# Eight experts by gated tokens, a new order of VectorE's work, ten turns for the table, and four unread products a turn

## The edit

The table's maxima are spread over ten turns of layer 0's attention (8 to 17), and the gather runs beside the last fourteen. In layer 1's attention VectorE's `weights` and `shifted_scores` are cut in two each and interleaved, two small steps change places, and TensorE makes four f16 products of 128x128 by 128x512 into a bank part that nobody reads, in each turn with a live e. The experts are written anew: each gate is spread over 128 partitions by an f16 product of a high and a low part with a selecting matrix, VectorE multiplies the tokens by it, and TensorE sums the eight products of the expert matrices with the gated tokens in one PSUM bank; the two best are found by `max` and `match_replace` without indices, the norm's last step is on GpSimd, and the loops are unrolled. Lines that the diff removes in `experts` are left out, as they stand in the kernel above, and so are the new declarations of its semaphores.

```diff
@@ -54,6 +54,7 @@
 LIST = GRPS * KEEP
 SLOT_BITS = 17
 BATCH = 8
+GATHER_FROM = 18
 NOWHERE = 1 << 24
 
 
@@ -861,11 +862,10 @@
 
     TS, BUFS = 4, 4
     PIECES = SLOTS // 128 // TS
-    EACH = PIECES // NCH
-
-    def __init__(self, nc, ctx, t, table):
-        assert not (self.EACH % self.BUFS or self.PIECES % NCH)
-        self.t, self.table = t, table
+
+    def __init__(self, nc, ctx, t, table, turns):
+        assert not self.PIECES % self.BUFS
+        self.t, self.table, self.steps = t, table, turns * Attention.STEPS
         self.loaded = [ctx.enter_context(nc.semaphore(f"slots_loaded_{k}")) for k in range(self.BUFS)]
         self.reduced = ctx.enter_context(nc.semaphore("slots_reduced"))
 
@@ -886,8 +886,8 @@
             pool.wait_ge(self.loaded[k], self.PIECES // self.BUFS * 16)
 
     def dve(self, dve, turn, s):
-        steps = 2 * KT
-        for n in range(turn * self.EACH + s * self.EACH // steps, turn * self.EACH + (s + 1) * self.EACH // steps):
+        at = turn * Attention.STEPS + s
+        for n in range(self.PIECES * at // self.steps, self.PIECES * (at + 1) // self.steps):
             k = n % self.BUFS
             dve.wait_ge(self.loaded[k], (n // self.BUFS + 1) * 16)
             dve.tensor_reduce(self.t["t_edge"][:, n * self.TS:(n + 1) * self.TS],
@@ -1230,6 +1230,7 @@
     share = sb("share", [128, QT * HEADS, BS])
     sm = sb("sm", [128, 2, 6, QT * HEADS])
     av = sb("av", [128, QT, QT, BS])
+    filler = sb("filler", [128, CH], F16)
     qb, kb, vb = t["M"][:, 1, :], t["O"][:, 0, :], t["O"][:, 1, :]
     four = t["S"][:, :, :].rearrange("p a (b n) -> p (a b) n", b=2)
     sbk, avb, pjb = four[:, 3, :], four[:, :, 0:128], four[:, 0, :]
@@ -1277,6 +1278,9 @@
             if live(g):
                 ln.pe_var(pe, g)
             if live(e):
+                pe.wait_ge(av_taken, e)
+                for _ in range(4):
+                    pe.matmul(four[:, 1, :], filler[:, 0:128], filler[:, :], start=True, stop=True)
                 pe.wait_ge(mixed, e + 1)
                 pe.wait_ge(added, e)
                 pe.wait_ge(s_taken, min(e + 2, GROUPS))
@@ -1300,9 +1304,8 @@
     def _(dve):
         score, mixing = Steps(dve, scores_own), Steps(dve, mix_own)
 
-        def shifted_scores(s):
+        def read_scores(s):
             small = sm[:, s % 2, :, :]
-            c3 = sc[:, s % 2, :, :, :].rearrange("p k h c -> p (k h) c")
             s4 = sbk.rearrange("p (k h c) -> p k h c", k=QT, h=HEADS)
             at = s % GPI * QT
             dve.wait_ge(s_ready, s + 1)
@@ -1312,6 +1315,10 @@
                                                 ALU.mult, ALU.add)
             score.inc(last)
             dve.tensor_reduce(small[:, 0, :], sbk.rearrange("p (t c) -> p t c", c=BS), AX.X, ALU.add).then_inc(s_taken, 1)
+
+        def shift_scores(s):
+            small = sm[:, s % 2, :, :]
+            c3 = sc[:, s % 2, :, :, :].rearrange("p k h c -> p (k h) c")
             dve.wait_ge(s_taken, s + 1)
             score.sync()
             score.inc(dve.tensor_scalar(small[:, 0, :], small[:, 0, :], SCALE / BS, 1.0, ALU.mult, ALU.add))
@@ -1319,14 +1326,12 @@
             score.sync()
             score.inc(dve.tensor_tensor(small[:, 1, :], small[:, 1, :], small[:, 0, :], ALU.max))
             score.sync()
-            score.inc(dve.tensor_tensor(c3, c3, wide(small[:, 1, :]), ALU.subtract))
-            score.sync()
-            dve.tensor_tensor(small[:, 2, :], small[:, 0, :], small[:, 1, :], ALU.subtract).then_inc(shifted, 1)
-
-        def weights(e):
+            score.inc(dve.tensor_tensor(small[:, 2, :], small[:, 0, :], small[:, 1, :], ALU.subtract))
+            dve.tensor_tensor(c3, c3, wide(small[:, 1, :]), ALU.subtract).then_inc(shifted, 1)
+
+        def normalised_weights(e):
             small = sm[:, e % 2, :, :]
             c3 = sc[:, e % 2, :, :, :].rearrange("p k h c -> p (k h) c")
-            m3 = mix[:, :].rearrange("p (t c) -> p t c", c=BS)
             dve.wait_ge(exped, e * 2 + 2)
             mixing.inc(dve.tensor_reduce(small[:, 3, :], c3, AX.X, ALU.add))
             mixing.sync()
@@ -1336,7 +1341,10 @@
             mixing.sync()
             dve.scalar_tensor_tensor(small[:, 5, :], small[:, 2, :], 1.0 / BS, small[:, 4, :], ALU.mult, ALU.mult) \
                .then_inc(node, 1)
-            mixing.inc(dve.tensor_tensor(m3, c3, wide(small[:, 4, :]), ALU.mult))
+            mixing.inc(dve.tensor_tensor(mix[:, :].rearrange("p (t c) -> p t c", c=BS), c3, wide(small[:, 4, :]), ALU.mult))
+
+        def mixed_weights(e):
+            m3 = mix[:, :].rearrange("p (t c) -> p t c", c=BS)
             dve.wait_ge(spread, e + 1)
             mixing.sync()
             mixing.inc(dve.tensor_tensor(m3, m3, share[:, :, :], ALU.add))
@@ -1349,9 +1357,13 @@
             if g == 0:
                 ln.dve_center(dve, 0, 0)
             if live(e):
-                weights(e)
+                normalised_weights(e)
             if live(s):
-                shifted_scores(s)
+                read_scores(s)
+            if live(e):
+                mixed_weights(e)
+            if live(s):
+                shift_scores(s)
             if live(f):
                 dve.wait_ge(v_ready, f + 1)
                 if f > 2:
@@ -1369,6 +1381,7 @@
     @block.gpsimd
     def _(pool):
         made = t["l1_made"]
+        pool.memset(filler[:, :], 1.0)
         pool.memset(t["avg"][:, :], 1.0 / C).then_inc(made, 1)
         pool.memset(t["eps"][:, :], TOK_EPS).then_inc(made, 1)
         pool.memset(kexp[:, :, :, :, :], 0.0).then_inc(made, 1)
@@ -1424,196 +1437,231 @@
...
+    LOW = 32
+    ROWS = LOW + EXPERTS
+    G_SCALE = 4096.0
+    PLACES = 4
...
+    gates = sb("gates", [128, QT, ROWS])
+    gt = sb("gt", [EXPERTS, 2, CH])
+    parts = sb("gate_parts", [128, 2, CH], F16)
+    pick = sb("pick", [128, EXPERTS, C], F16)
+    pick_one = sb("pick_one", [ROWS, EXPERTS])
+    gx = sb("gated_x", [128, PLACES, CH])
+    xh3 = sb("xh", [128, 3, CH])
     y = sb("y", [128, 2, CH])
     gate_scratch = sb("gate", [128, 1])
+    rbk, gtb, yb = t["M"][:, 1, :], t["O"][:, 0, :], t["O"][:, 1, :]
+    wide_banks = t["S"][:, :, :].rearrange("p a (b n) -> p (a b) n", b=2)
     img = out.rearrange("b c n -> c b n")
     block = ctx.enter_context(nc.Block())
+    TURNS = range(GROUPS + 2)
     @block.tensor
     def _(pe):
+        def spread_gate(m, x):
+            n = m * EXPERTS + x
+            if n >= PLACES:
+                pe.wait_ge(scaled, n - PLACES + 1)
+            pe.matmul(wide_banks[:, x % PLACES, :], pick[:, x, :], parts[:, m % 2, :], start=True, stop=True) \
+              .then_inc(wide_ready, 1)
+        ln.pe_mean(pe, 0)
+        for g in TURNS:
+            f, m = g - 1, g - 2
             if live(f):
                 pe.wait_ge(ln.normed, f + 1)
                 pe.wait_ge(r_taken, f)
                 for k in range(QT):
+                    last = pe.matmul(rbk[:, k * EXPERTS:(k + 1) * EXPERTS], xh3[:, f % 3, k * 128:(k + 1) * 128],
                                      t["rw"][:, :], start=True, stop=True)
                 last.then_inc(r_ready, 1)
+            if live(m):
+                pe.wait_ge(summed, m)
+                pe.wait_ge(gt_taken, m + 1)
+                pe.matmul(yb, t["eb"][:, :], gt[:, m % 2, :], start=True, stop=False)
+                for x in range(EXPERTS):
+                    n = m * EXPERTS + x
+                    pe.wait_ge(scaled, n + 1)
+                    last = pe.matmul(yb, t["ew"][:, x, :], gx[:, n % PLACES, :], start=False, stop=(x == EXPERTS - 1))
+                    last.then_inc(multiplied, 1)
+                    if x + PLACES < EXPERTS:
+                        spread_gate(m, x + PLACES)
+                    if x == 0 and live(g):
+                        ln.pe_var(pe, g)
+                    if x == 4 and live(f):
+                        pe.wait_ge(gated, f + 1)
+                        for k in range(QT):
+                            last = pe.transpose(gtb[0:ROWS, k * 128:(k + 1) * 128], gates[:, k, :], t["ident"][:, :])
+                        last.then_inc(gt_ready, 1)
+                    if x == 5 and live(g + 1):
+                        ln.pe_mean(pe, g + 1)
+            else:
+                if live(g):
+                    ln.pe_var(pe, g)
+                if live(f):
+                    pe.wait_ge(gated, f + 1)
+                    for k in range(QT):
+                        last = pe.transpose(gtb[0:ROWS, k * 128:(k + 1) * 128], gates[:, k, :], t["ident"][:, :])
+                    last.then_inc(gt_ready, 1)
+                if live(g + 1):
+                    ln.pe_mean(pe, g + 1)
             if live(f):
+                pe.wait_ge(split, f + 1)
+                if f == 0:
+                    pe.wait_ge(made, 3)
+                for x in range(PLACES):
+                    spread_gate(f, x)
     @block.scalar
     def _(act):
         load_exp_and_ln(nc, act)
+        for g in TURNS:
+            f, m = g - 1, g - 2
```

(144 more changed lines are left out.)

78 lines of the change are left out of this document (removed).

## The program it belongs to

```python
# layer 0: full attention over 4096 positions, 4 heads of 32, batch 4
qkv = einsum('oc,bchw->bohw', qkv_w, group_norm(x)) + qkv_b
attn = softmax(einsum('bhid,bhjd->bhij', q, k) * d ** -0.5)
x = x + (proj_w @ einsum('bhij,bhjd->bhid', attn, v) + proj_b)
# layer 1: attention inside blocks of 32 tokens and their mean, with a bias and a gate from 4194304 edges
t = to_tokens(x)
scores = einsum('bnqhd,bnkhd->bnqkh', q, k) * hd ** -0.5 + w_bias     # k, v: 32 tokens and their mean
probs = softmax(where(mask == 0, -1e9, scores), axis=3)
t = t + einsum('bnqkh,bnkhd->bnqhd', probs + gate, v) @ proj_w + proj_b
# layer 1: eight experts, the two best of each token
x = layer_norm(t)
router_probs = softmax(x @ router_w + router_b)
top_p, top_i = top_k(router_probs, 2)
top_p = top_p / sum(top_p)
expert_out = einsum('bnd,edc->bnec', x, expert_w) + expert_b
t = t + einsum('bnk,bnkc->bnc', top_p, take_along_axis(expert_out, top_i))
```

## Where the time went without the edit

| what | before |
|---|---|
| time, median of 3 (lowest, highest) | 5269.86 us (5267.77, 5274.21) |
| time of the profiled execution, its span | 5272.55 us, 5270.7 us |
| PE, DVE, ACT, POOL busy | 4525.9 us, 4245.9 us, 2467.9 us, 2037.1 us |
| mean granted clock of TensorE | 0.971 |
| table's maxima (L893), first and last start | 1498.8 us, 2474.0 us |
| gather (L1064), first and last start | 2481.5 us, 4017.3 us |
| layer 1's attention, its output (L1367), first and last start, 32 times | 4373.5 us, 4738.7 us |
| experts, their output (L1580), first and last start, 32 times | 4770.6 us, 5267.3 us |

### One profiled run, no edit

The page is one execution under the profiler, slowest core; times in us unless marked ns, Lnnn a source line. Parts: engine busy times, 40 slices in busy tenths (PEclk is TensorE's granted clock), DMA queues, the critical chain, the costliest instruction groups (busy, mean ns, idle before and its releaser), DMA issues. The chain is left out here.

```text
span 5270.7 us, 139626 instructions
## 1 busy us (share of the span) xinstructions
PE 4525.9 (86%) x58178; PEld 1950.4 (37%) x58178; DVE 4245.9 (81%) x8678; ACT 2467.9 (47%) x2691; POOL 2037.1 (39%) x2342
## 2 busy tenths in 40 slices
PE   0006999999999999999999999999999987778888
PEld 0001344444433333333444444444444424433443
DVE  9997777877788888888777777778777717778988
ACT  0000455555555555555555555555555565541111
POOL 3206666666621111112666666666667002220000
PEclk9997899999999999999999999999999998879999
DMA  9901000000022222222000000000001010000000
GB/s 386 422 22 52 15 16 16 18 19 18 22 67 84 86 85 84 85 84 67 19 19 20 20 18 16 16 11 11 11 13 24 6 56 24 2 2 14 16 16 18
DMA packets 156202, 263.83 MB, mean 50 GB/s; under 512 B 77176, under 2 KB 103680, under 8 KB 142848
## 3 DMA queue, kind: packets, MB, share of 16 engines
q1 hardware_dynamic: 70912, 118.52, 6.7%
q0 software_dynamic: 74224, 69.66, 5.3%
q10 hardware_dynamic: 10512, 67.44, 3.1%
HBM read 144.87 MB, written 85.26 MB: 44 GB/s over the span
## 5 line engine op out<-in xcount | busy, mean ns | idle before, releaser
L373 DVE TENSOR_REDUCE mx<-M 128x1 f32<-128x512 f32 x4096 | 2701.9, 687 | 627.5 <-PE M L86 600.5
L244 ACT ACTIVATE probs<-S 128x1024 f32<-128x1024 f32 x2048 | 2097.9, 1024 | 1660.5 <-PE S L86 1648.6
L86 PE MATMUL M<-k_stack,q_stack 96*32 96x512 f16 x16384 | 1746.5, 387 | 54.5 <-DVE mx L373 34.9
L86 PE MATMUL S<-q_stack,k_stack 97*32 97x512 f16 x16384 | 1310.5, 379 | 8.2 <-PEq L1681 6.9
L1064 POOL DMA_INDIRECT gval<-in_edge_values,gidx x1024 | 971.1, 948 | 342.7 <-issue 342.7
L304 PE MATMUL O<-probs,v 128*32 128x512 f32 x8192 | 1090.1, 593 | 0.6 <-ACT o_sums L232 0.3
L315 PE MATMUL O<-probs,ones 128*32 128x512 f32 x8192 | 1090.0, 592 | 0.0
L86 PEld LDWEIGHTS M<-k_stack,q_stack 96*32 96x32 f16 x16384 | 507.9, 94 | 1013.4 <-DVE mx L373 635.6
L86 PEld LDWEIGHTS S<-q_stack,k_stack 97*32 97x32 f16 x16384 | 514.0, 97 | 818.1 <-issue 575.7
L838 POOL DMA_INDIRECT slot_table<-ev,idx x640 | 625.0, 977 | 240.5 <-issue 240.5
L634 PE MATMUL M<-mv,gmat 128*128 128x8 f32 x2 | 0.6, 356 | 406.6 <-DVE mv L611 406.6
(11 more groups left out here) (186 smaller groups left out, 3060.8 us busy)
## 6 DMA issues: line engine op xcount, KB each, us to landing
slot_table<-edge_zero ACTq DMA_DIRECT2D x64, 1024.0 KB, 20.2
edge_rc<-in_edges SPq DMA_DIRECT2D x32, 1024.0 KB, 10.3
list<-slot_table POOLq DMA_DIRECT2D x128, 256.0 KB, 3.3
slots<-slot_table POOLq DMA_DIRECT2D x128, 256.0 KB, 3.3
gval<-in_edge_values,gidx POOLq DMA_INDIRECT x1024
x_norm<-in_x SPq DMA_DIRECT2D x62, 256.0 KB
k_stack<-stage SPq DMA_DIRECT2D x384, 32.0 KB
q_stack<-stage SPq DMA_DIRECT2D x384, 32.0 KB
```

The source lines that it names most:

```text
L86: last = pe.matmul(out[r:r + D, :], stationary[:, r:r + D], moving, **flags)
L244: act.activation(t["probs"][:, (g * self.STEPS + s) % PROBS, :], t["S"][:, s % 2, :], ACT.Exp, scale=SCALE) \
L373: dve.reduce_max(t["mx8"][:, block % 2, row, kc:kc + 1], bank, AX.X).then_inc(self.m_taken, 1)
```

## Forecast, written ahead of the run

Each stage was bounded differently: layer 0's attention by TensorE, the old experts by a VectorE chain. Savings of 15 (layer 0), 35 (layer 1's attention) and 52 us (experts) sum to 102 us, giving 5168 us, range 5115 to 5208.

## On the chip

| | before | after |
|---|---|---|
| time, median (lowest, highest) | 5271.36 us (5267.77, 5274.21) | 5133.43 us (5130.93, 5137.99) |
| span of the profiled execution | 5270.7 us | 5136.4 us |
| PE, DVE, ACT, POOL busy | 4525.9, 4245.9, 2467.9, 2037.1 us | 4503.9, 4043.2, 2486.7, 2074.9 us |
| layer 0's last output (VectorE's last addition) | 4326.2 us | 4317.0 us |
| layer 1's attention, first and last output | 4373.5, 4738.7 us | 4364.6, 4667.7 us |

A forecast was written before the change was run, and what follows sets the result against it.

The forecast's parts named there:

- Experts: In the experts: a turn falls from 16.0 to about 14.4 us, TensorE near 13.1 plus about 1 us stall; 52 us saved.
- Layer 1's attention: In layer 1's attention: hidden GpSimd wait, attention product 0.9 us earlier and raised clock save 1.1 us a turn, 35 in all.
- the clock: In layer 1's attention: four unread products should raise the granted clock from about 0.84; no separate size given.
- Layer 0: In layer 0's attention: the same 256 reductions over ten turns collide less, giving back about 15 of 56 us excess.
- The gather: On GpSimd beside layer 0's attention: starts two turns later, its reserve shrinks from 244.8 to about 15 us, just fits.
- The foreseen dangers: Gather misses layer 0's attention end by 60 us, experts' handshakes stretch their turn to 18 us: 5300 us; slower, chance 0.02.

## Review

### Why the prediction was right, and where its terms were off

The prediction was 5168 us, range 5115 to 5208, from three gains of 15, 35 and 52 us; measured were 5133.4 us. Its direction and range held; the whole gain was a third larger than its sum, with two terms too small and one too large.

The main cause of the gain is two stages whose turns were chains through VectorE. The experts' turn fell from 16.02 to 13.85 us, 67.5 us over 31 intervals, and layer 1's attention from 11.78 to 9.78 us, 62.1 us. That the experts' part comes from their new computation is shown: with the old experts put back alone, without loops, the turn was 16.05 us and the kernel 5201.7 us. In the new computation VectorE is busy 8.9 us a turn instead of 14.6, with eight scalings of 0.68 us in the place of 32 scaled sums, while TensorE does the adding; TensorE is now the busier engine, 93% of the time. How much of the 2.2 us is the scalings' and how much the shorter choice of the two best experts' is not taken apart. Putting the norm's last step on GpSimd was no gain by itself: with the old experts it made the turn 0.9 us longer.

Experts, foreseen as 14.4 us a turn and 52 us, because TensorE needs 13.1 us and waits about 1 us behind the low parts of the gates. The mechanism was right: TensorE became the bound, and this wait was the one that was left. The sizes were off by a little each. The two numbers give 14.1 and not 14.4 us. With the low parts made after the last scalings a full turn was 12.8 us and TensorE was busy throughout, so its own work is 12.8 us, not 13.1; the wait cost 1.2 us, for a full turn of 14.0 us, and the shorter last turns bring the mean to 13.85. VectorE, foreseen at 11.5 us, needed 8.9, which did not matter. Before the first output 4.4 us were lost, for which the prediction had no term; net the stage gave 63 and not 52 us. That loss is not the new experts' own: with the same experts and the table's maxima over eight turns this way took 32.0 instead of 36.3 us, with the clock at 0.72 instead of 0.63.

Layer 1's attention, foreseen as 1.1 us a turn, 35 us in all: this is the step that failed in size, by 27 us. It counted a wait of 0.9 us for GpSimd's share, a start of TensorE's attention product 0.9 us earlier, and some clock. At full clock the new order is worth about 0.7 us a turn (10.5 us with the old order, 9.76 with the new), and the rest of the 2.00 us, the larger part, lay in turns that ran partly at half clock (granted clock 0.84 before, 0.99 after): the clock was the mis-sized term. The order and the four unread products share in it. The order alone was worth 1.01 us a turn and the products alone 0.27, both 2.00; the 0.27 is from a kernel whose executions differ by 20 us, so how far the two help each other is not firmly shown. The products work through the clock alone, as a turn at full clock takes 9.76 us with or without them. One thing in the old order was also overlooked: in most turns one of three operations of VectorE, two of them of 16 columns, ran into GpSimd's norm and was drawn out, the small ones from 0.17 to as much as 1.28 us; this made 25.7 us in all over 32 turns with the old order and the products. In the profile before, the small subtraction had a mean of 531 ns against 175 for its like. What this cost the kernel is not shown.

Layer 0, foreseen as 15 of 56 us of excess: 10 us came, by traces with eight and with ten table turns that end it at 4326.0 and 4315.9 us on average. That most of the cost stays with each reduction was right. The excess was taken too large, because the eight turns of 122 us were compared with the mean of 115 us of all that follow; the ordinary turns next to them take 117.9 us, so that it was about 35 us, and 25 are left.

The gather was foreseen to fit with about 15 us to spare. It fitted, with 6.0: the two turns given up were 117.9 us each and not 115, and the gather itself took 2.4 us longer.

The foreseen dangers did not come: no gather past the end, and no handshake that stretches the experts. Their price of 5300 us does not follow from its own numbers: 60 us for the gather and 2 us more in each of 32 turns, with 15 and 35 us saved elsewhere, make about 5343 us.

### What to carry to other kernels

When a stage's turn is a chain on one engine, moving the chain's bulk to another engine is worth the difference up to that engine's own work, and the first thing to look for afterwards is the single wait that keeps the new bound from being busy all the time. Here one exchange of two steps, the low parts of the gates after the last scalings, was worth 40 us more (5093.0 us). Gains in order and gains in clock need not add: measure each alone and both together, and look at how far the executions of each kernel scatter. To tell the two apart, compare turns at full clock with each other. A tiny instruction with a mean several times that of its like marks a collision, and the move of work to GpSimd has to be planned around what VectorE does at that moment.

### What the runs showed of the hardware

While GpSimd's product of 128x512 runs (1.27 to 1.55 us in the rows read here), some of VectorE's instructions do not get on: a subtraction of two SBUF tensors of 16 columns took 1.12 instead of 0.17 us, a `tensor_scalar` of 8 columns 1.32 instead of 0.28. With the old order of layer 1's attention this met 26 of 32 turns, and the small operations so caught ended 0.03 us after GpSimd's product. Others are untouched: the scalings in the new experts, with one operand in PSUM, lasted 676 to 689 ns in all 256 cases, though 31 of them overlapped GpSimd's norm (as at 4878.61 us, 1.27 us, beside the last of three in a row).

The Trainium skill, page "SBUF — State Buffer", section "SBUF: two separate sides", says that VectorE and GpSimd share a pair of ports under an exclusive lock that is held for a whole instruction, and that VectorE needs it with two SBUF inputs or in a two-port mode. This case's traces agree: the two instructions that waited read SBUF alone, and the 0.68 us scalings, with one SBUF tensor and one PSUM tensor, never did. That the `tensor_scalar` was in such a mode is not shown by a row here.

TensorE's clock fell in layer 1's attention without any long wait. Without the unread products it was 0.92 from 4400 to 4650 us, where the longest single wait was 2.2 us; one mean product there, after waits of 0.41 and 1.44 us in its turn, took 2.04 us (1.2 GHz) instead of 1.10 (2.4 GHz). Four unread products of 0.22 us start to start, in the gap before the attention product, brought the granted clock to 0.99, with single waits of at most 1.0 us, and cost nothing on the path.
